# Gathered rows of a mixture-of-experts feed-forward: split into fp16 halves and transposed by DMA in place of TensorE transposes

### Which function is being tuned?

```python
def ffn(x, ...):                              # T = 16384 rows, h = 256, 8 experts, FF = 1024
    xn = rmsnorm(x) * norm_weight
    probs = softmax(xn @ router_w.T + router_b)
    gates, idx = top_k(probs.T, T // 8)       # 2048 rows for each expert
    xe = xn[idx]
    hmid = gelu(einsum('ech,efh->ecf', xe, fc1_w) + fc1_b)
    ye = einsum('ecf,ehf->ech', hmid, fc2_w) + fc2_b
    out = zeros.at[idx].add(ye * gates); gate_sums = zeros.at[idx].add(gates)
    return out / maximum(gate_sums, 1e-9)

x = x + 0.5 * ffn(layernorm(x))
x = x + attention(layernorm(x))
x = x + 0.5 * ffn(layernorm(x))
```

### Which lines change?

The gathered rows are split into halves while they still lie with rows on partitions: ScalarE writes the fp16 high half of each block of 128 rows and VectorE the remainder, both into one buffer `xs`. For each block SyncE then issues one transposing DMA that turns both halves (128 x 512, fp16) into four blocks of columns in `xt`. The transposes on TensorE and their PSUM reads go. SyncE's loads are put in another order around these DMAs, and a gather waits for the split in place of the transposes.

```diff
-        xt_h = sb("xt_h", [P, 2, KD, S], F16, shared)
-        xt_l = sb("xt_l", [P, 2, KD, S], F16, shared)
+        xs = sb("xs", [P, TG, 2, D], F16, shared)
+        xt = sb("xt", [P, 2, 2, KD, S], F16, shared)
...
             def ffn_loads(layer):
...
+                def columns(n):
+                    wait(sp, s_h, KF * (n - 1))
+                    for t in range(TG):
+                        sp.wait_ge(s_xsl, TG * n + t + 1)
+                        sp.dma_start_transpose(xt[:, n % 2, :, :, t * P:(t + 1) * P].rearrange("p h k s -> p (h k) s"),
+                                               xs[:, t].rearrange("p h d -> p (h d)")).then_inc(s_xt[n % 2], 16)
+
+                w1_in(E0)
+                w2_in(E0)
+                columns(N0)
+                sp.wait_ge(s_gate, layer + 1)
+                sp.dma_start(gate_d.rearrange("(e t p) a -> t e (p a)", e=NE, p=P), gate[:, :, :]).then_inc(s_gate_d, 16)
+                w1_in(E0 + 1)
+                columns(N0 + 1)
+                w2_in(E0 + 1)
+                for m in range(1, LAST):
+                    n, ahead = N0 + m, (N0 + m) // NC + 2
+                    if m + 1 < LAST:
+                        columns(n + 1)
+                    if ahead < E0 + NE:
+                        if n % NC == 2:
+                            w1_in(ahead)
+                        if n % NC == 3:
+                            w2_in(ahead)
...
                 def gather(n):
                     E, c = divmod(n, NC)
                     pool.wait_ge(s_idx, E + 1)
-                    wait(pool, s_xt, KD * (n - 1))
+                    wait(pool, s_xsl, TG * (n - 1))
...
-                def xt_hi(n):
-                    wait(act, s_h, KF * (n - 1))
-                    for k in range(KD):
-                        act.wait_ge(s_xt, KD * n + (k + 1))
-                        copy(xt_h[:, n % 2, k, :], ps[0][:, k, :]).then_inc(s_xth, 1)
+                def rows_hi(n):
+                    act.wait_ge(s_xe[n % 2], 16 * TG * (n // 2 + 1))
+                    wait(act, s_xt[(n - 1) % 2], 16 * TG * ((n - 1) // 2 + 1) if n > 0 else 0)
+                    for t in range(TG):
+                        copy(xs[:, t, 0, :], xe[:, n % 2, t, :]).then_inc(s_xsh, 1)
...
-                def xt_lo(n):
-                    for k in range(KD):
-                        dve.wait_ge(s_xth, KD * n + (k + 1))
-                        dve.tensor_tensor(xt_l[:, n % 2, k, :], ps[0][:, k, :], xt_h[:, n % 2, k, :], ALU.subtract).then_inc(s_xtl, 1)
+                def rows_lo(n):
+                    for t in range(TG):
+                        dve.wait_ge(s_xsh, TG * n + t + 1)
+                        dve.tensor_tensor(xs[:, t, 1, :], xe[:, n % 2, t, :], xs[:, t, 0, :], ALU.subtract).then_inc(s_xsl, 1)
...
-                def xt(n):
-                    pe.wait_ge(s_xe[n % 2], 16 * TG * (n // 2 + 1))
-                    transposes(ps[0], xe[:, n % 2], s_xt, lambda k: wait(pe, s_xtl, KD * (n - 1) + (k + 1)))
-
                 def fc1(n, f):
                     E = n // NC
                     if f == 0:
-                        pe.wait_ge(s_xtl, KD * (n + 1))
+                        pe.wait_ge(s_xt[n % 2], 16 * TG * (n // 2 + 1))
...
-                                      (xt_h[:, n % 2, k, :], xt_l[:, n % 2, k, :]), k == 0, k == KD - 1)
+                                      (xt[:, n % 2, 0, k, :], xt[:, n % 2, 1, k, :]), k == 0, k == KD - 1)
...
-                xt(N0)
                 for m in range(LAST + 1):
...
                         if m >= 1:
                             fc2(n - 1, t)
-                        if t == 0 and m + 1 < LAST:
-                            xt(n + 1)
```

More of the change, by code:

```diff
@@ L284, in macaron @@
         s_sc = [sem("s_sc0"), sem("s_sc1")]
-        s_xt, s_xth, s_xtl = sem("s_xt"), sem("s_xth"), sem("s_xtl")
+        s_xt = [sem("s_xt0"), sem("s_xt1")]
+        s_xsh, s_xsl = sem("s_xsh"), sem("s_xsl")
         s_h, s_gelu, s_hh, s_hl = sem("s_h"), sem("s_gelu"), sem("s_hh"), sem("s_hl")
@@ L372, in ffn_loads, with w1_in @@
             def ffn_loads(layer):
-                for e in range(NE):
-                    E = e + layer * NE
+                N0, E0 = layer * NC * NE, layer * NE
+                LAST = NC * NE
+                def w1_in(E):
                     wait(sp, s_w1, KD * E)
-                    sp.dma_start(w1_st[:, :, :], fc1_t[e].rearrange("(k p) f -> p k f", p=P)).then_inc(s_w1d, 16)
+                    sp.dma_start(w1_st[:, :, :], fc1_t[E - E0].rearrange("(k p) f -> p k f", p=P)).then_inc(s_w1d, 16)
@@ L377, in ffn_loads, with w2_in @@
+                def w2_in(E):
                     wait(sp, s_w2, 4 * E)
                     wait(sp, s_b2, E)
[L379 to L383, removed]
+                    sp.dma_start(w2_st[:, :, :], fc2_t[E - E0].rearrange("(k p) d -> p k d", p=P)).then_inc(s_w2d, 16)
+                    sp.dma_start(b2_st[:, :], fc2_b[E - E0].rearrange("(a d) -> a d", a=1).broadcast_to([P, D])).then_inc(s_b2d, 16)
@@ L663, in ffn @@
                     w1_hi(E0, k)
-                xt_hi(N0)
+                rows_hi(N0)
                 for h in range(4):
@@ L676, in ffn @@
                         if t == 0 and m + 1 < LAST:
-                            xt_hi(n + 1)
+                            rows_hi(n + 1)
                         if ahead < E0 + NE:
@@ L980, in ffn @@
                     w1_lo(E0, k)
-                xt_lo(N0)
+                rows_lo(N0)
                 b2_rows(E0)
@@ L994, in ffn @@
                         if t == 0 and m + 1 < LAST:
-                            xt_lo(n + 1)
+                            rows_lo(n + 1)
                         if more:
```

### Where does the old version spend its time?

One profiled execution on the slowest core, in us unless ns is written; L12 is line 12 of the kernel. 1 busy time (PEld: TensorE's weight loads), 2 busy tenths in 40 slices (PEclk: granted clock), 3 DMA queues, 4 the chain that ended last, 5 costly groups with the idle time before them and its releaser, 6 DMA issues.

```text
span 2435.7 us, 44815 instructions
## 1 busy us (share of the span) xinstructions
PE 2068.6 (85%) x15994; PEld 1486.2 (61%) x15994; DVE 1433.2 (59%) x3680; ACT 1400.3 (57%) x2648; POOL 1239.7 (51%) x1527
## 2 busy tenths in 40 slices
PE   4721699999999999499999999412999999999997
PEld 4610366666666666377777777301666666676665
DVE  6888654444444432288889888697445444444431
ACT  6910466666666665267777777302666666666653
POOL 6601566676666664343344344103666667666663
PEclk9555799999999999799999999755999999999998
DMA  8890243343343322222332232201234334334332
GB/s 278 275 320 10 81 87 60 68 90 64 64 87 69 63 47 35 52 90 85 103 103 93 88 103 86 81 0 45 72 70 89 59 66 89 64 64 87 53 45 27
DMA packets 169413, 207.74 MB, mean 85 GB/s; under 512 B 20528, under 2 KB 156720, under 8 KB 169008
## 3 DMA queue, kind: packets, MB, share of 16 engines
q1 hardware_dynamic: 111920, 138.47, 17.6%
q0 software_dynamic: 57344, 67.29, 17.0%
HBM read 120.76 MB, written 101.71 MB: 91 GB/s over the span
## 4 chain that ended last, share of the span: by engine, by line
PE 79%; DVE 12%; issue 3%; ACT 3%; POOL 2%; DMA 2%; POOLq 0%; SPq 0%; DVEq 0%; ACTq 0%
PE ps L1090 23%; PE ps L1091 23%; PE ps L1092 23%; DVE junk L839 4%; PE ps L1111 4%; PE ps L1196 1%; ACT zz L585 1%; PE ps L1252 1%; DVE nmax L1042 1%; DMA z_d<-zz 1%; PE ps L1157 1%; PE ps L1209 1%; DVE bst L766 1%; POOL xe L494 1%; DVE seen L923 0%
## 5 line engine op out<-in xcount | busy, mean ns | idle before, releaser
L951 DVE SCALAR_TENSOR_TENSOR hid_l<-hf,hid_h 128x512 f16<-128x512 f32 x512 | 355.3, 694 | 663.9 <-ACT hid_h L559 662.8
L1091 PE MATMUL ps<-w_l,hid_h 128*128 128x256 f16 x2048 | 558.6, 273 | 0.0
L1092 PE MATMUL ps<-w_h,hid_l 128*128 128x256 f16 x2048 | 558.6, 273 | 0.0
L1090 PE MATMUL ps<-w_h,hid_h 128*128 128x256 f16 x2048 | 558.6, 273 | 0.0
L634 ACT ACTIVATE hf<-ps,b 128x512 f32<-128x512 f32 x512 | 350.7, 685 | 164.9 <-PE ps L1092 157.4
L1090 PE MATMUL ps<-xt_h,w_h 128*128 128x512 f16 x1024 | 390.7, 382 | 2.8 <-DVE xt_l L947 2.8
L1091 PE MATMUL ps<-xt_l,w_h 128*128 128x512 f16 x1024 | 390.5, 381 | 0.0
L1092 PE MATMUL ps<-xt_h,w_l 128*128 128x512 f16 x1024 | 390.3, 381 | 0.0
L559 ACT ACTIVATE hid_h<-hf 128x512 f16<-128x512 f32 x512 | 322.3, 630 | 16.2
L559 ACT ACTIVATE ys<-ps,weight 128x256 f32<-128x256 f32 x256 | 121.2, 473 | 363.9 <-PE ps L1092 363.9
L494 POOL DMA_INDIRECT xe<-z_d,tok x256 | 263.9, 1031 | 100.3 <-issue 77.4
(11 more groups left out here) (227 smaller groups left out, 4123.9 us busy)
## 6 DMA issues: line engine op xcount, KB each, us to landing
w_st<-fc_t SPq DMA_DIRECT2D x32, 1024.0 KB, 5.8
xin<-x SPq DMA_DIRECT2D x32, 512.0 KB, 5.3
z_d<-zz SPq DMA_DIRECT2D x32, 512.0 KB, 4.1
xin<-x_d SPq DMA_DIRECT2D x32, 512.0 KB, 5.4
out<-x SPq DMA_DIRECT2D x32, 512.0 KB, 3.0
z_d<-z SPq DMA_DIRECT2D x32, 512.0 KB, 4.5
xe<-z_d,tok POOLq DMA_INDIRECT x256
weight<-gate_d,gate_at POOLq DMA_INDIRECT x256, 2.3
```

The source lines that it names most:

```text
L951: dve.scalar_tensor_tensor(hid_l[:, n % 2, f, :], hf[:, f % HF, :], HS, hid_h[:, n % 2, f, :], ALU.mult, ALU.subtract).then_inc(s_hl, 1)
L1090: pe.matmul(dst, lh, rh, start=first, stop=False)
L1091: pe.matmul(dst, lh, rl, start=False, stop=False)
L1092: return pe.matmul(dst, ll, rh, start=False, stop=last)
```

### What were the times without the change?

| | |
|---|---|
| median of 3 runs | 2437.72 us (2437.62 to 2438.26) |
| the profiled execution's own time | 2437.42 us |
| its span in the profile | 2435.7 us |
| TensorE (PE) busy | 2068.6 us, 85% |
| VectorE (DVE) busy | 1433.2 us, 59% |
| ScalarE (ACT) busy | 1400.3 us, 57% |
| GpSimd (POOL) busy | 1239.7 us, 51% |
| mean granted TensorE clock | 0.916 |

### What happened to the run time?

New time over old: 0.9784, so faster.

| | before | after |
|---|---|---|
| median of 8 runs | 2437.77 us (2437.5 to 2438.3) | 2385.25 us (2384.18 to 2386.68) |
| ratio | | 0.9784, 95% interval 0.9774 to 0.9795 |
| span of the profiled execution | 2435.7 us | 2382.8 us |
| PE / DVE / ACT / POOL busy | 2068.6 / 1433.2 / 1400.3 / 1239.7 us | 2009.1 / 1444.1 / 1402.7 / 1237.3 us |

The kernel became 52.5 us faster. TensorE lost 59.5 us of busy time; the other engines hardly changed. In the profile after, a line number of an engine's program is higher by 27 than before (`split3` was L1090 to L1092 and is L1117 to L1119), in the later TensorE functions by 23 (pick: L1209, now L1232).

A forecast was written before the change was run, and what follows sets the result against it. The prediction took TensorE to bound the two feed-forward stages: 2437.7 us, minus 54 for transposes removed in 62 groups, plus 8 for the first group of each layer, gave 2392 us, with a range of 2377 to 2460 us.

The forecast's parts named there:

- TensorE bounds these stages: In the two feed-forward stages TensorE sets the time, busy for the whole window at full clock in two stretches.
- 62 runs of eight transposes at 0.87 us (54 us) would come off: Groups prepared while TensorE computes another: 62 x 0.87 = 54 us off the end, if fc1 never waits for columns.
- four transposing DMAs hide behind the three quarters of a group: In each running group, 16 us of matmuls remain, leaving the four DMAs about 14 us to land before fc1 stalls.
- 6 us for each DMA, one after another: Rival in each group: four DMAs take 24 us against 14, kernel ends near 3000 us; chance of slower 0.20.
- ScalarE and VectorE have room for four pieces of 256 columns: Beside TensorE in the feed-forward: ScalarE busy 153 and VectorE 112 of 240 us; the split takes some 2.5 us.
- 3 to 5 us for each layer, 8 in all: First group of each layer: rows, split, DMA and only then fc1, nothing to hide behind; 8 us added in all.
- the other term: Transposes removed from TensorE in the 62 groups prepared during another group: 62 x 0.87 = 54 us off the end.

### Why the prediction came out right, and the one term that was wrong

The measured outcome, 52.5 us (2437.77 to 2385.25 us), has one main cause: TensorE is busy without a gap in the feed-forward stages (240 of 240 us in a stretch of them at full clock, before and after), so the fp32 transposes that it no longer does come straight off the end. With a run of eight unused transposes put back on TensorE in 62 of the 64 groups, where the old ones stood, and everything else left as changed, the kernel took 2437.48 us: the 52.2 us that they cost are the gain to within 0.3 us. The group of 512 rows went from 22.59 to 21.73 us, and back to 22.59 with them.

- That TensorE bounds these stages, and that 62 runs of eight transposes at 0.87 us (54 us) would come off, was right but for two runs. The run in the first group of each layer stood ahead of pauses that TensorE made anyway, for lists from VectorE; without those two, 60 x 0.87 = 52.2 us.
- That four transposing DMAs hide behind the three quarters of a group that the old transposes had after them (16 us, about 14 of them after the split) was right, with room. SyncE issues them 1.31 us apart, and where the landing could be read, with every DMA issued three times, the last lands 2.5 us after its issue begins: four take an estimated 6.4 us (3 x 1.31 + 2.5), where a plain DMA lands the same 512 KB in 4.1. With every DMA issued twice, fc1 waited only in the first two groups of a layer, but for 0.3 us (2410.95 us); issued three times, SyncE's issues set the length of every group (25.1 to 25.4 us on the mean in place of 21.5, 2652.28 us). The forecast feared 6 us for each DMA, one after another, which would have ended near 3000 us. It named that as open, since the trace before held no such DMA; so this part was a bet that came good.
- That ScalarE and VectorE have room for four pieces of 256 columns was right: 4 x 0.40 us and 4 x 0.42 us for a group, where two pieces took 1.2 and 1.4 us, with no new wait of TensorE in the running groups.
- The step that failed is the term "3 to 5 us for each layer, 8 in all" for the first group, which has nothing to hide behind. The delay itself was well sized: from the landing of the gathered rows to the first fc1 it took 3.4 us before (261.74 to 265.12) and 8.2 after (262.05 to 270.28), 4.8 more in the first layer, and 4.1 more in the second. But it was charged to the end without asking what TensorE meets next. Before the change TensorE met a wait of 3.27 us for VectorE's lists at the first pick; starting later, it meets none, and the pick starts 0.26 us later than before. The second layer is alike, with a wait of 3.76 us before and none after. With the first groups back on TensorE and the others by DMA, the kernel took 2387.18 us, no better than 2385.25. The term is about 0 in place of 8. With the 1.8 us that the other term had too much (54 in place of 52.2) that makes 6.2 of the 6.7 us between the forecast (2392 us) and the result; the two errors went opposite ways, so they hid part of each other.

The Trainium skill, in "VectorE: DVE Perf Modes", section "The three transpose paths", lists a 128x128 bf16 transpose at 390 ns on TensorE and at 1309 ns by DMA. Read as a price list, that would speak against the change. The trace agrees that a transposing DMA takes long (1.31 us from one to the next, though for 128x512 here); but what it takes was beside the path, and TensorE's 0.87 us for eight (fp32 here) were on it.

### What carries over to other kernels?

When one engine has no gap in a stage, its cheapest side work is worth its full duration, and a slower unit that is free may do it: what counts is whether the slower way lands within the slack, here four DMAs of 1.31 us each against 16 us. Before a delay at the start of a stage is charged, look for the next wait of the delayed engine: a later start may only shorten that. And test both ends: put the removed work back as dead work to prove what the gain is, and multiply the new work to see how much room is left: here twice the DMAs still hide in the running groups and three times don't, and in the first two groups of a layer twice is already too many.

### What did the runs show of the hardware that I had not expected?

- A transposing DMA of 128x512 fp16 keeps SyncE's queue for 1.27 us, and a row of them comes at 1.31 us each: 128 KB in 1.31 us is about 100 GB/s. A plain load of eight times the size lands in 5.4 us, about 194 GB/s:

```profile
w_st<-fc_t SPq DMA_DIRECT2D x32, 1024.0 KB, 5.4
```

The Trainium skill, in "Advanced Engine Details and Errata", section "X-Bar Transpose (TRN2)", says that transpose DMAs are as fast as regular ones. The runs here don't show that: with one queue and pieces of 128 KB, twelve in a row came no faster than one every 1.31 us.
- The transposes move many small packets. Before and after:

```profile
DMA packets 169413, 207.74 MB, mean 85 GB/s; under 512 B 20528, under 2 KB 156720, under 8 KB 169008
DMA packets 308677, 241.30 MB, mean 101 GB/s; under 512 B 159792, under 2 KB 295984, under 8 KB 308272
```

Those under 512 B grew by 139,264, which is 544 for each of the 256 DMAs, 241 B each on the mean. In the running groups the DMA share rose from 0.36 to 0.58, and TensorE waited for no gather, scatter or column there.
- A pause of TensorE can cost more than its length. After pauses of 4.98 us (every DMA issued twice) and 4.49 us (first groups on TensorE) the clock was at 0.50 for the next 4 us, and after one of 3.12 us (every DMA issued three times) it was at 0.77 in the next stretch. In the kernel before it stayed at full speed after the pause of 3.27 us in the first layer, but fell after that of 3.76 us in the second. The pick behind that pause, and the stretch of 4 us that follows:

```profile
1705.06 0.40 PE L1209 MATMUL ps<-counts_now,tile_of 128*128 128x128 f16 x4 [3.76 <-DVE tile_of L916]
...
1706.00:1710.00 4.00, 4.00 (x12) 1.46 (x11) 2.10 (x4) 1.54 (x3) 2.95 (x4) 0.58 0.54 167
```

So the length of the pause alone does not tell whether the clock falls.
